# One written-out sequence between an attention loop and an expert loop, and the split of the mixing weights on GpSimd

### Which function is being tuned?

```python
h = tok(x, emb_table, W_in, b_oah)
h = h + attn(layernorm(h), w_qkv, w_out, b_out)      # softmax over 128 keys, 4 heads
xn = layernorm(h) * gamma + beta                     # the expert layer from here
logits = xn @ Wr + br
top_vals, top_idx = top_k(logits, 2)
w_full = one-hot rows of top_idx weighted by softmax(top_vals)
for e in range(8):
    y += (gelu(xn @ W1[e] + b1[e]) @ W2[e] + b2[e]) * w_full[..., e]
return h + y
```

### What does the change do?

The written-out attention steps 32 to 34 and expert steps 0 to 3 become one list for each engine, `transition`, in which work of the two halves is mixed; the wait of TensorE for all of the attention output moves from ahead of the expert step to the second layer of group 0, and the two waits before the first layer are parted. In the expert step, GpSimd adds the output bias earlier, writes `wfull` once, and makes the high parts and the low part of the weights itself, ahead of the transpose; the subtraction on VectorE is gone. The lists of VectorE and GpSimd are left out here but for GpSimd's beginning, and the other two are cut.

```diff
-        wfull = ring("wfull", [T, 3, GB, E])
+        wfull = ring("wfull", [T, GB, E])
+        wpart = ring("wpart", [T, 3, GB, E], F32R)
...
-            for k in range(LOOP_A[1], NG + 3):
+            for k in range(LOOP_A[1], NG):
                 attention_step(k, k % 2)
                 if k >= NG + EARLY:
                     expert_step(k - NG, k % 2)
-            handover()
-            steps(expert_step, 3, LOOP_B[0])
+            transition()
             looped(eng, expert_step, LOOP_B)
...
             def all_weights(g, r):
                 ge(pool, b_prod, 4 * (g - 1))
+                pool.wait_ge(b_hmul, g + 1)
+                pool.tensor_tensor(wfull[r][:], hmul[r][:], hot2[r][:], ALU.add).then_inc(b_w, 1)
+
+            def weights_high(g, r):
+
                 ge(pool, bpe_wT, g - 1)
                 pool.wait_ge(b_hmul, g + 1)
-                pool.tensor_tensor(wfull[r][:], hmul[r][:].unsqueeze(1).broadcast_to([T, 3, GB, E]),
-                                   hot2[r][:].unsqueeze(1).broadcast_to([T, 3, GB, E]), ALU.add).then_inc(b_w, 1)
+                pool.tensor_tensor(wpart[r][:, 0:3:2], hmul[r][:].unsqueeze(1).broadcast_to([T, 2, GB, E]),
+                                   hot2[r][:].unsqueeze(1).broadcast_to([T, 2, GB, E]), ALU.add).then_inc(b_whigh, 1)
+
+            def weights_rest(g, r):
+                pool.wait_ge(b_w, g + 1)
+                pool.wait_ge(b_whigh, g + 1)
+                pool.tensor_tensor(wpart[r][:, 1], wfull[r][:], wpart[r][:, 0].bitcast(F32), ALU.subtract).then_inc(b_wlow, 1)
...
+                if live(k + 2):
+                    add_output_bias(k + 2)
                 if live(k - 2):
                     half_gap(k - 2, par)
                     first_weight(k - 2, par)
                     hot_difference(k - 2, par)
                     spread_weight(k - 2, par)
-                if live(k + 2):
-                    add_output_bias(k + 2)
-                if live(k - 2):
                     all_weights(k - 2, par)
-
-            def handover():
-                pool.wait_ge(s_h1, 2 * NG)
...
+                    weights_high(k - 2, par)
+                    weights_rest(k - 2, par)
+
+            def transition():
+                add_output_bias(2)
+                add_output_bias(3)
+                add_epsilon(0, 0)
...
                 if at(g, 0) and p == 0:
                     pe.wait_ge(s_exp, B)
+                if at(g, 0) and p == 1:
                     pe.wait_ge(s_pt, B)
...
             def second_layer(g, b, r):
 
+                if at(g, 0) and b == 0:
+                    pe.wait_ge(s_on, B // 2)
...
             def turn_weights(g, r):
 
-                pe.wait_ge(b_w, g + 1)
+                pe.wait_ge(b_wlow, g + 1)
...
-                pe.transpose(Wb[0:3 * GB * E, 256:256 + T], wfull[r][:], ident[:]).then_inc(bpe_wT, 1)
+                pe.transpose(Wb[0:3 * GB * E, 256:256 + T], wpart[r][:].bitcast(F32), ident[:]).then_inc(bpe_wT, 1)
...
             def weigh_biases(g, r):
 
-                pe.wait_ge(b_wlow, g + 1)
+                pe.wait_ge(b_wT, g + 1)
...
+            def transition():  # TensorE
+                dots(60, 0, 0, 30)
...
+                weigh(62, 0, 1, 31)
+                turn_x(0, 0)
+                weigh(62, 1, 1, 31)
+                turn(126, 0)
+                logits(0, 0)
+                turn(127, 1)
+                first_layer(0, 0, 0)
+                first_layer(0, 1, 0)
+                turn_x(1, 1)
+                weigh(63, 2, 1, 31)
+                first_layer(0, 2, 0)
+                logits(1, 1)
+                weigh(63, 3, 1, 31)
+                first_layer(0, 3, 0)
+                turn_weights(0, 0)
+                first_layer(1, 0, 1)
+                second_layer(0, 0, 0)
...
+            def transition():  # ScalarE
...
+                normalise_rows(0, 0)
+                take_turned(124, 0)
+                exps(63, 0)
+                take_turned(125, 1)
+                exps(63, 1, (0,))
+                take_x(0, 0)
+                exps(63, 1, (1,))
+                take_x_high(0, 0)
+                take_turned(126, 0)
+                normalise_rows(1, 1)
+                squash_gap(0, 0)
+                take_turned(127, 1)
+                activate(0, 0, 0)
+                activate(0, 1, 0)
...
-            def weights_low(g, r):
-
-                mid = slice(GB * E, 2 * GB * E)
-                dve.wait_ge(b_wT, g + 1)
-                dve.tensor_tensor(wT[r][mid], Wb[mid, 256:256 + T], wT[r][mid].bitcast(F32), ALU.subtract).then_inc(b_wlow, 1)
...
-                if live(k - 3):
-                    weights_low(k - 3, opp)
```

More of the change, by code:

```diff
@@ L227, in build_program @@
         s_heads2 = sem("a_heads2")
-        b_whalf, b_wlow, s_b2_part = sem("b_whalf"), sem("b_wlow"), sem("b2_part")
+        b_whalf, b_whigh, b_wlow, s_b2_part = (sem(n) for n in ("b_whalf", "b_whigh", "b_wlow", "b2_part"))
         s_store = [sem("store_a"), sem("store_b")]
@@ L256, in looped, with sweeps @@
                 step(2 * i + 1, 1)
-        def sweeps(eng, attention_step, expert_step, handover):
+        def sweeps(eng, attention_step, expert_step, transition):
             steps(attention_step, 0, LOOP_A[0])
             looped(eng, attention_step, LOOP_A)
-            for k in range(LOOP_A[1], NG + 3):
+            for k in range(LOOP_A[1], NG):
                 attention_step(k, k % 2)
@@ L439, in expert_step @@
                     spread_weight(k - 2, par)
-                if live(k + 2):
-                    add_output_bias(k + 2)
-                if live(k - 2):
                     all_weights(k - 2, par)
-            def handover():
-                pool.wait_ge(s_h1, 2 * NG)
-            sweeps(pool, step, expert_step, handover)
+                    weights_high(k - 2, par)
[4 more added lines that the diff above has]
+                add_epsilon(0, 0)
+                add_output_bias(4)
+                inverse_deviation(0, 0)
+                pool.wait_ge(s_xn, 30)
+                add_pair(58, 116, 0)
+                pool.wait_ge(s_xn, 30)
+                add_pair(59, 118, 1)
+                pool.wait_ge(s_xn, 31)
+                add_pair(60, 120, 0)
+                add_epsilon(1, 1)
+                inverse_deviation(1, 1)
+                hot_difference(0, 0)
+                add_epsilon(2, 0)
+                half_gap(0, 0)
+                inverse_deviation(2, 0)
+                first_weight(0, 0)
+                spread_weight(0, 0)
+                all_weights(0, 0)
+                weights_high(0, 0)
+                pool.wait_ge(s_xn, 31)
+                add_pair(61, 122, 1)
+                weights_rest(0, 0)
+                add_epsilon(3, 1)
+                pool.wait_ge(s_xn, 32)
+                add_pair(62, 124, 0)
+                inverse_deviation(3, 1)
+                half_gap(1, 1)
+                hot_difference(1, 1)
+                first_weight(1, 1)
+                spread_weight(1, 1)
+                all_weights(1, 1)
+                weights_high(1, 1)
+                weights_rest(1, 1)
+                pool.wait_ge(s_xn, 32)
+                add_pair(63, 126, 1)
+                add_output_bias(5)
+            sweeps(pool, step, expert_step, transition)
         @block.tensor
@@ L690, in expert_step @@
                     second_layer(k - 3, 3, opp)
-            def handover():
-                pe.wait_ge(s_on, B // 2)
-            sweeps(pe, step, expert_step, handover)
+            def transition():
+                dots(60, 0, 0, 30)
+                turn_normalised(31, 1)
+                turn(119, 1)
+                weigh(59, 2, 1, 29)
+                keys(31, 1, False)
+                weigh(59, 3, 1, 29)
+                turn(120, 0)
+                dots(61, 2, 0, 30)
+                turn(121, 1)
+                values(31, 1)
+                weigh(60, 0, 0, 30)
+                turn(122, 0)
+                dots(62, 0, 1, 31)
+                weigh(60, 1, 0, 30)
+                turn(123, 1)
+                weigh(61, 2, 0, 30)
+                weigh(61, 3, 0, 30)
+                turn(124, 0)
+                dots(63, 2, 1, 31)
+                turn(125, 1)
+                weigh(62, 0, 1, 31)
[15 more added lines that the diff above has]
+                second_layer(0, 0, 0)
+                weigh_biases(0, 0)
+                first_layer(1, 1, 1)
+                second_layer(0, 1, 0)
+                turn_x(2, 0)
+                second_layer(0, 2, 0)
+                logits(2, 0)
+                first_layer(1, 2, 1)
+                first_layer(1, 3, 1)
+                turn_weights(1, 1)
+                second_layer(0, 3, 0)
+            sweeps(pe, step, expert_step, transition)
         @block.scalar
@@ L851, in expert_step @@
                     activate(k - 2, 4, par)
-            def handover():
-                pass
-            sweeps(act, step, expert_step, handover)
+            def transition():
```

(111 more changed lines are left out.)

### What did one profiled run look like?

One profiled execution on the slowest core, in us unless ns is written; L12 is line 12 of the kernel. 1 busy time (PEld: TensorE's weight loads), 2 busy tenths in 40 slices (PEclk: granted clock), 3 DMA queues, 4 the chain that ended last, 5 costly groups with the idle time before them and its releaser, 6 DMA issues.

```text
span 678.2 us, 28492 instructions
## 1 busy us (share of the span) xinstructions
PE 634.5 (94%) x9441; PEld 490.7 (72%) x9441; DVE 586.9 (87%) x2113; ACT 546.4 (81%) x1347; POOL 262.9 (39%) x539
## 2 busy tenths in 40 slices
PE   4599999999999999999998699999999999999996
PEld 3367776777777777777775478887788778887785
DVE  3678888888888888888885499999999999999998
ACT  0078888887888888888888798899988898899882
POOL 2436344343443435444364433333333333333310
PEclk9999999999999999999999699999999999999999
DMA  5211111111111111111000000000000000000001
GB/s 129 71 51 47 41 45 36 49 46 40 43 39 48 40 44 45 39 46 37 27 2 1 2 10 18 12 11 15 15 15 15 15 15 15 8 15 15 18 18 25
DMA packets 45539, 20.79 MB, mean 31 GB/s; under 512 B 40739, under 2 KB 41379, under 8 KB 45507
## 3 DMA queue, kind: packets, MB, share of 16 engines
q1 hardware_dynamic: 40626, 19.12, 10.9%
q10 hardware_dynamic: 4832, 1.12, 0.8%
q0 software_dynamic: 48, 0.13, 0.1%
HBM read 16.06 MB, written 4.29 MB: 30 GB/s over the span
## 4 chain that ended last, share of the span: by engine, by line
PE 59%; issue 17%; ACT 8%; DVE 8%; POOL 4%; DMA 1%; SPq 1%; DVEq 1%; POOLq 1%; ACTq 0%
PE psT L505 11%; PE psO L655 9%; PE psS L496 9%; ACT prob L737 7%; PE psO L518 6%; PE psM L587 5%; PE psM L597 5%; PE psS L644 4%; PE psT L644 3%; PE psM L557 2%; PE psM L530 1%; PE psM L543 1%; DVE prod L1057 1%; POOL wfull L411 1%; PE psM L668 1%
## 5 line engine op out<-in xcount | busy, mean ns | idle before, releaser
L737 ACT ACTIVATE prob<-psS,nmax 128x128 f32<-128x128 f32 x512 | 145.0, 391 | 1.5 <-DVE nmax L919 1.4
L655 PE MATMUL psO<-w_sb,hT 128*64 128x64 f32 x4096 | 133.5, 224 | 0.7 <-DVE prod L1000 0.7
L655 PEld LDWEIGHTS psO<-w_sb,hT 128*64 128x64 f32 x4096 | 124.6, 138 | 8.7 <-DVE prod L1000 0.8
L745 ACT COPY probT<-psT 128x512 f32<-128x512 f32 x128 | 79.4, 621 | 44.5 <-PE psT L505 44.5
L919 DVE TENSOR_REDUCE nmax<-psS 128x4 f32<-128x512 f32 x128 | 84.7, 683 | 17.7 <-PE psS L496 17.6
L505 PE MATMUL psT<-ident,prob 128*128 128x128 f32 x512 | 84.3, 287 | 9.7 <-ACT prob L737 9.3
L1010 DVE TENSOR_REDUCE yout<-prod 128x64 f32<-128x576 f32 x128 | 92.5, 743 | 0.0
L1000 DVE TENSOR_TENSOR prod<-psO,wfull 128x512 f32<-128x512 f32 x128 | 87.7, 687 | 1.9 <-PE psO L655 0.8
L820 ACT ACTIVATE hT<-psS,b_sb 128x512 f32<-128x512 f32 x128 | 80.6, 686 | 5.0 <-PE psS L644 5.0
L820 ACT ACTIVATE hT<-psT,b_sb 128x512 f32<-128x512 f32 x128 | 84.3, 687 | 0.0
L518 PE MATMUL psO<-u,probT 128*64 128x65 f32 x2048 | 80.6, 227 | 2.1 <-DVE onorm L929 0.7
(11 more groups left out here) (141 smaller groups left out, 1217.4 us busy)
## 6 DMA issues: line engine op xcount, KB each, us to landing
ids<-x_ids SPq DMA_DIRECT2D x32, 256.0 KB, 3.2
pe_rows<-table SPq DMA_DIRECT2D x128, 48.0 KB, 1.8
out<-yout SPq DMA_DIRECT2D x32, 128.0 KB, 1.9
qkv<-w_qkv ACTq DMA_DIRECT2D x2, 192.0 KB, 4.4
w_f<-w ACTq DMA_DIRECT2D x2, 128.0 KB
w_sb<-w ACTq DMA_DIRECT2D x1, 256.0 KB
b_diag<-b ACTq DMA_DIRECT2D x12, 2.0 KB
table<-emb_tab SPq DMA_DIRECT2D x1, 96.0 KB, 4.7
```

The source lines that it names most:

```text
L655: last = pe.matmul(Y[b % 2][t:t + 64].rearrange("p (c e) -> p e c", e=E)[:, e, :], hT[r][:, e, tok + t:tok + t + 64], w2_sb[:, e, :], star ...
L737: last = act.activation(prob[q][:, 2 * p + r, :], S[r][:, (2 * q + p) * T:(2 * q + p + 1) * T], ACT.Exp, bias=nmax[r][:, q, p:p + 1])
L745: act.copy(probT[q][:], PT[q][:].rearrange("p (h i) -> p h i", h=HEADS)).then_inc(s_pt, 1)
```

### What were the times without the change?

| what | value |
|---|---|
| time, median of 3 runs | 680.1 us (680.08 to 681.16) |
| the profiled execution | 679.95 us, its span 678.2 us |
| TensorE busy | 634.5 us, 94% of the span |
| VectorE busy | 586.9 us, 87% |
| ScalarE busy | 546.4 us, 81% |
| GpSimd busy | 262.9 us, 39% |

### What did the forecast say?

ScalarE was taken to bound the handover's gain, TensorE's idle before the weights' transpose the loop's, with TensorE and VectorE both full there. Sum: 680.1 - 5.7 - 1.8 = 672.6 us, range 668 to 677.5 us.

### Faster or slower?

Run time went down by 1.1%.

The changed kernel takes 673.07 us (median of 4 runs, 671.87 to 675.54) against 680.09 us for the kernel before; the ratio is 0.9888, 95% interval 0.9867 to 0.9909. The profiled execution took 671.87 us, its span is 670.1 us. It is the fastest of the four, while that of the kernel before lies at its median, so the traces differ by 8.1 us where the medians differ by 7.0 us.

A forecast was written before the change was run, and what follows sets the result against it.

The forecast's parts named there:

- The handover's gain of 5.7 us from ScalarE's idle: Handover, 360 to 390 us: ScalarE idles 7.2 us, about 1.5 us of idle is kept, so 5.7 us are gained.
- Nothing for the clock: Handover: shorter pauses should cost TensorE less clock, but ScalarE then sets the pace, so nothing was added.
- The loop's gain of 1.8 us: Expert loop: TensorE's idle before the weights' transpose, 1.4 us in 200 us, comes back; 1.8 us over all steps.
- The two extra GpSimd operations paid for by the bias addition: Expert loop: two more GpSimd operations, about 0.7 us, against the 734 ns bias addition no longer ahead of the weights.
- That the transpose would not wait: Expert loop: TensorE's transpose of the weights would not wait, with routing also reaching GpSimd up to 0.28 us earlier.
- The way to the other side: Expert loop: extra GpSimd operations make the transpose 0.4 us late in 28 steps, 11 us, near 685 us; slower 0.11.

### Why was the prediction right in its sum, and which step failed?

The main cause of the outcome is the handover, the stretch from the first score product of attention pair 60 to the first product of expert group 2, where the expert loop begins. With the written-out handover alone the kernel took 673.99 us against 681.08 us (ratio 0.9911, 0.9883 to 0.9938), and the stretch fell from 45.8 to 39.8 us while everything behind it took as long as before. With the whole change that stretch took 39.3 us, 6.5 us less, and the loop and the end 2.35 us less. The predicted time, 672.6 us, lies within 0.5 us of the measured 673.07 us, but that closeness is partly luck: several steps of the forecast were off, and their errors partly cancel.

- **The handover's gain of 5.7 us from ScalarE's idle: right in place, and near in size only with the clock's help.** ScalarE was idle for 8.1 us of the old 45.8 us stretch and for 3.0 us of the new 39.3 us, so 5.1 us came back where 5.7 were forecast. The other 1.4 us of the 6.5 us are a smaller busy time of ScalarE between the two marks, 37.74 against 36.36 us: 91 of its instructions fall between them, where it was 93. These figures are from a run whose clock did not fall.
- **Nothing for the clock: this step failed.** It held that ScalarE sets the pace, so that a clock that no longer falls brings nothing. With 40 useless transposes put into TensorE's waits, the old order kept its clock (0.997 to 1.000 in the mean, against 0.986 to 0.991) and the kernel took 677.81 us against 680.77 us, 3.0 us less. ScalarE's idle was in part TensorE's half clock: up to the transpose of the first expert group's weights it was idle for 8.1 us of 35.4 us in the kernel before, and for 5.8 us of 32.9 us with the waits filled. So of what the handover lost, some 3 us hung on the clock, and what the order alone brought beyond that is smaller than the 5.7 us: at mean clocks of 0.996 and above, the kernel with the new handover alone took 673.7 to 674.0 us, some 4 us less than the old order with its waits filled. That is an estimate, as these are different sets of runs and the useless transposes cost some time of their own. The runs of the changed kernel show the clock too: with a mean of 0.996 and 0.999 they took 672.08 and 671.87 us, with 0.990 and 0.991 they took 675.54 and 674.06 us. The median of 673.07 us lies between. The Trainium skill, page "TensorE: Matmul & The Clock Gate", section "HAM oscillation — how this bites in real kernels", describes this: work that follows a long wait of the array runs at the lower of its two clock levels. The trace agrees, with several shorter waits close together in place of the page's one long wait for a DMA: after waits of 1.58 and 1.30 us, four transposes took 1.09 us, against 0.63 us with the waits filled.
- **The loop's gain of 1.8 us: right in mechanism, undersized.** The weights did come too late to TensorE's transpose, as said, and the part behind the handover gained 2.35 us. The term counted only the 1.4 us for which TensorE's multiplication stood idle in 200 us. Over the whole trace, its weight loading included, TensorE waited 4.6 us for the weights, ahead of 18 of 32 transposes. Moving the bias addition alone cut that to 1.1 us ahead of 2 and gained 3.7 us behind the handover, with VectorE's subtraction still in place, so TensorE and the late weights set the pace, not VectorE, though it was busy for 197.5 of 200 us.
- **The two extra GpSimd operations paid for by the bias addition: right as a balance, but they ate the gain.** From the start of the chain behind the routing (`hdif`) to the finished weights it was 1.60 us before, 1.12 us with the bias addition moved alone, and 1.65 us after. So the addition's 734 ns had held the weights up by only 0.48 us, and the two operations, put at 0.7 us, added 0.53 us. That the transpose would not wait did not quite hold: TensorE still waited 2.1 us ahead of 4 of the 32, and in a step of the loop the last part was ready at 516.12 us and the transpose began at 516.17 us. That part of the change, the weights' parts on GpSimd and the subtraction gone from VectorE, cost time. Behind the old handover, with the addition moved in both, the kernel took 679.86 us with it and 677.09 us without, in runs beside the same runs of the kernel before, with intervals of the two ratios that just do not overlap. Behind the new handover it was 673.07 us with it and 670.84 us without, and the part behind the handover 276.4 against 275.5 us; there the intervals overlap. The change would have been faster without it, by some 1 to 3 us. The Trainium skill, page "GPSIMD Engine Reference", section "Engine selection", advises VectorE for elementwise work with two inputs. The trace agrees as far as it goes: an operation of 128x32 elements took 254 ns on GpSimd, and VectorE's comparison of the same shape 185 ns.
- **The way to the other side**, a transpose that comes 0.4 us late in every step, did not happen, because the bias addition left the chain in the same edit; the kernel forecast there at 685 us took 673.07 us.

What stays open: why the loop with the whole of the weights' change gained 1.4 us behind the old handover and 2.35 us behind the new one.

### What carries over to other kernels?

At a seam between two pipelines, read the idle time of the engine with the most work and the granted clock together: pauses of TensorE cost once as pauses and again as slower work behind them, on which the other engines wait. In a loop where two engines look full, find the short chain that joins them, and look for work that merely stands inside it: moving one addition of 0.73 us ahead of the wait gained 3.7 us in the loop and its end, and taking 0.28 us a step off VectorE, at the price of two more operations in the chain, lost 0.9 to 2.3 us of it again. When something leaves such a chain, count what the same edit puts in its place, and measure each part of an edit alone: a part that costs time hides behind one that gains.

### What did the runs show of the hardware?

The granted clock differs between runs of one kernel, and the time follows it: 671.87 us at 0.999 and 675.54 us at 0.990 for the changed kernel, 673.68 us at 1.000 and 676.09 us at 0.992 with the new handover alone. Transposes whose output nobody reads are enough to keep it up: with 40 of them the mean rose from about 0.99 to 0.997 and above. GpSimd's small operations cost much the same however small they are: 203 ns for 128x4 elements and 254 ns for 128x32, against 323 ns for 128x64 and 736 ns for 128x256. So the three operations that took the place of one of 128x96 elements (388 ns) take 831 ns together, more than twice as long, for 128x128 elements in all.
